# A ninth place for the chunks of x, and another order for h's low part, C's loads, the first loads and the last stores

### Which function is being tuned?

```python
w = weight[adapter_ids]                       # one of 8 weights (2048 x 2048) per batch
x = x + einsum('bsi,boi->bso', x, w)          # layer 0, x: 8 batches x 512 tokens x 2048
base_out = einsum('bti,oi->bto', x, W) + b    # layer 1: one weight for all batches
lora_h   = einsum('bti,bir->btr', x, A)       # A, Bm: rank 16, one pair per batch
lora_out = einsum('btr,bro->bto', lora_h, Bm)
x = x + base_out + lora_out * 2.0
```

### What was edited?

x gets nine places in SBUF (`x_rows`), in turn, so that chunk c+1 of the next batch is loaded when chunk c of this one is used up, where it was chunk c. The unused tensor ahead of it shrinks by as much. The first loads all go on SyncE's queue, x's chunks in between w's two halves, the second row of ids and the bias after them; GpSimd waits for the chunk before the last. The low part of the last h is made ahead of stage two's sums, and TensorE waits for it at the third tile of step 1; h's last store moves from tile 8 to 10, the wait for it to 17, and C's first loads are given out one by one (`C_LOADS`). The stores of the last step's two C tiles leave from SyncE and ScalarE.

```diff
@@ -87,6 +87,7 @@
     BM = 3
     SPLITS = 2
     LOW = 4 * Q * 4
+    XS = XC + 1
 
     def scratch(name, shape):
         return nc.dram_tensor(name, shape, F32, kind="Internal").ap()
@@ -105,6 +106,12 @@
 
         return sum(x1_writes(i) for i in range(n % 2, n + 1, 2))
 
+    def x_rows(b, c):
+
+
+        place = (b * XC + c + XC - 1) % XS
+        return slice(place * KX, (place + 1) * KX)
+
     def xc_sums(until):
         return sum(HAS_SUM[s % INNER] for s in range(until))
 
@@ -135,8 +142,8 @@
                 return first.enter_context(nc.sbuf_tensor(name, shape, dt))
 
             q_raw = [sb1(f"q_raw{i}", [P, 2, HALF, P]) for i in range(3)]
-            sb1("q_rest", [P, 1920])
-            x_raw = sb1("x_raw", [P, KT, TOK])
+            sb1("q_rest", [P, 1920 - KX * TOK])
+            x_raw = sb1("x_raw", [P, XS * KX, TOK])
             w_raw = [sb1(f"w_raw{s}", [P, KT, P]) for s in range(2)]
             w_hi = [sb1("w_hi0", [P, KT, P], F32R)]
             x_hi = sb1("x_hi", [P, KT, TOK], F32R)
@@ -176,7 +183,8 @@
             c_sum = [c0, c1, c2, c3]
         bank_y, bank_x = banks[0:4], banks[4:8]
 
-        ids_loaded = sem("ids_loaded")
+        ids0_loaded = sem("ids0_loaded")
+        ids1_loaded = sem("ids1_loaded")
         bias_loaded = sem("bias_loaded")
         w_loaded = [[sem(f"w_loaded{s}_{part}") for part in range(PARTS)] for s in range(2)]
         w_hi_done = sem("w_hi_done")
@@ -217,6 +225,8 @@
         low_rank_done = sem("low_rank_done")
         low_rank_added = sem("low_rank_added")
         c_loaded = [[sem(f"c_loaded{q}_{i}") for i in range(4)] for q in range(4)]
+        y0_last = sem("y0_last")
+        y2_last = sem("y2_last")
         y_stored = [[sem(f"y_stored{q}_{i}") for i in range(4)] for q in range(4)]
         term_done = sem("term_done")
         xc_hi_done = sem("xc_hi_done")
@@ -242,6 +252,14 @@
         def piece(u, which):
             return q_raw[u % 3][:, which // 2, which % 2 * Q:(which % 2 + 1) * Q]
 
+        def place_of(group, quad, i):
+
+            return group * 4 + quad % 2 * 2 + i % 2, quad // 2 * HALF + i // 2 * Q
+
+
+        C_LOADS = {6: (0, 0), 8: (0, 3), 11: (0, 1), 13: (0, 2), 18: (1, 0), 20: (1, 2), 22: (1, 1), 24: (1, 3),
+                   26: (2, 0), 28: (2, 2), 30: (2, 1), 32: (2, 3)}
+
 
         q_store = [[(0, 0), (6, 1), (5, 3)], [(1, 3), (4, 2)], [(2, 0)], [(3, 1)]]
         Q_STORES = [3, 5, 6, 7]
@@ -250,12 +268,14 @@
 
         @block.sync
         def _(sp):
-            sp.dma_start(ids_sb[:, 0, :], ids0).then_inc(ids_loaded, 16)
-            sp.dma_start(ids_sb[:, 1, :], ids1).then_inc(ids_loaded, 16)
+            def load_x_first(c):
+                sp.dma_start(x_raw[:, x_rows(0, c)], xT[0, c]).then_inc(x_first[c], 16)
+
+
+            sp.dma_start(ids_sb[:, 0, :], ids0).then_inc(ids0_loaded, 16)
             for c in range(2):
-                sp.dma_start(x_raw[:, c * KX:(c + 1) * KX], xT[0, c]).then_inc(x_first[c], 16)
-            sp.dma_start(bias_sb[:], bias).then_inc(bias_loaded, 16)
-            sp.wait_ge(ids_loaded, 32)
+                load_x_first(c)
+            sp.wait_ge(ids0_loaded, 16)
             for b in range(NB):
                 adapter = sp.value_load(ids_sb[0:1, 0, b:b + 1], min_val=0, max_val=ADAPTERS - 1)
                 for t in range(NT):
@@ -267,6 +287,12 @@
                         ks = slice(part * KP, (part + 1) * KP)
                         sp.dma_start(w_raw[s][:, ks], w0T[bass.ds(adapter, 1), t, :, ks]
                                      .rearrange("a p k o -> (a p) k o")).then_inc(w_loaded[s][part], 16)
+                        if n == 0:
+                            for c in ((2, 3), range(4, XC))[part]:
+                                load_x_first(c)
+                    if n == 1:
+                        sp.dma_start(ids_sb[:, 1, :], ids1).then_inc(ids1_loaded, 16)
+                        sp.dma_start(bias_sb[:], bias).then_inc(bias_loaded, 16)
 
             def load_bm(i):
                 b, o = low_rank_place(i)[0:2]
@@ -277,6 +303,8 @@
                 sp.dma_start(hm[:].bitcast(F32), hs[low_rank_place(i)[0]]).then_inc(hm_loaded, 16)
 
             sp.wait_ge(q_stored, UNITS * INNER * 16)
+
+            sp.wait_ge(x1_sum, TILES - NT + KX)
             for s in range(SEQ):
                 for m in range(Q):
                     n = s * Q + m
@@ -299,10 +327,17 @@
                             sp.wait_ge(h_stored, NB * 16)
                             load_hm(i + 1)
 
+
+            b, t = place_of(SEQ // PER_GROUP - 1, 0, INNER_INTO[INNER - 1])
+            for m in range(Q):
+                sp.wait_ge(acc_free, (SEQ - 1) * Q + m + 1)
+                sp.dma_start(yT[b, t + m], c0[:, INNER_INTO[INNER - 1], m]).then_inc(y0_last, 16)
+            sp.wait_ge(y0_last, Q * 16)
+
         @block.gpsimd
         def _(pool):
             def load_x(b, c):
-                pool.dma_start(x_raw[:, c * KX:(c + 1) * KX], xT[b, c]).then_inc(x_loaded[c], 16)
+                pool.dma_start(x_raw[:, x_rows(b, c)], xT[b, c]).then_inc(x_loaded[c], 16)
 
             def load_a(b):
                 slot = pool.value_load(ids_sb[0:1, 1, b:b + 1], min_val=0, max_val=SLOTS - 1)
@@ -351,10 +386,6 @@
                     source = xss[group, B_SUM[o], right, row:row + Q]
                 pool.dma_start(xq[q][:], source.rearrange("t p n -> p t n")).then_inc(xq_loaded[q], 16)
 
-            def place_of(group, quad, i):
-
-                return group * 4 + quad % 2 * 2 + i % 2, quad // 2 * HALF + i // 2 * Q
-
             def load_c(group, quad, i):
                 b, t = place_of(group, quad, i)
                 pool.dma_start(c_sum[quad][:, i], x1s[b, t:t + Q].rearrange("t p n -> p t n")
@@ -366,11 +397,11 @@
                 pool.tensor_tensor(w[:, 1], w[:, 1].bitcast(F32), w[:, 0].bitcast(F32), ALU.subtract
                                    ).then_inc(wl_ready, 1)
 
-            for c in range(2, XC):
-                pool.dma_start(x_raw[:, c * KX:(c + 1) * KX], xT[0, c]).then_inc(x_first[c], 16)
-            pool.wait_ge(ids_loaded, 32)
+            pool.wait_ge(ids1_loaded, 16)
+            pool.wait_ge(x_first[XC - 2], 16)
             load_a(0)
             load_q(0)
+            load_x(1, 0)
             negatives = 0
             for b in range(NB):
                 for t in range(NT):
@@ -389,8 +420,11 @@
                         pool.wait_ge(x1_neg_done, negatives)
                         pool.dma_start(xss[b // 4, i, b % 2, t % HALF], x1_neg[s][:],
                                        accum_op=ALU.add).then_inc(x1_stored[s], 16)
-                    if b < NB - 1 and t % KX == KX - 1:
-                        load_x(b + 1, t // KX)
+                    if t % KX == KX - 1:
+
+                        next_b, next_c = divmod(b * XC + t // KX + XS, XC)
+                        if next_b < NB:
+                            load_x(next_b, next_c)
                     if t in (0, 6):
                         load_b(b, t // 6)
                     if t in (4, 10):
@@ -435,19 +469,16 @@
                         pool.wait_ge(xc_ready, (s + 2) * SPLITS)
                         for q in ((1, 3), (0,), (2,))[j - 3]:
                             load_xq(outer + 1, q)
-                if n == 5:
-                    for i in (0, 3, 1, 2):
-                        load_c(0, 0, i)
-                if n == 8:
-
+                if n == 10:
                     store_h(NB - 1)
+                if n == 17:
+
                     pool.wait_ge(h_stored, NB * 16)
                     pool.wait_ge(b_stored, NB * 2 * 16)
                     for i in range(2):
                         pool.wait_ge(x1_stored[i], x1_stores(TILES - 2 + i) * 16)
-                if n in (9, 13):
-                    for i in (0, 2, 1, 3):
-                        load_c(0, (1, 2)[n // 13], i)
+                if n in C_LOADS:
+                    load_c(0, *C_LOADS[n])
                 if step == 1 and s >= 1:
 
 
@@ -467,15 +498,10 @@
                                     pool.wait_ge(acc_free, (done + 1) * Q)
                                     pool.dma_start(yT[b, t:t + Q].rearrange("t p n -> p t n"), c_sum[quad][:, i]
                                                    ).then_inc(y_stored[quad][i], 16)
-                                if not load and done == SEQ - 1:
-                                    for m in range(Q):
-                                        pool.wait_ge(acc_free, done * Q + m + 1)
-                                        pool.dma_start(yT[b, t + m], c_sum[quad][:, i, m]
-                                                       ).then_inc(y_stored[quad][i], 16)
             for quad in range(4):
                 for i in range(4):
                     last = LAST[quad] == OUTER - 1 and INNER_LAST[i] == INNER - 1
-                    pool.wait_ge(y_stored[quad][i], (1 + (Q if last else 1)) * 16)
+                    pool.wait_ge(y_stored[quad][i], (1 if last else 2) * 16)
 
         @block.scalar
```

(22 more changed lines are left out.)

### Where does the old version spend its time?

One profiled execution on the slowest core, in us unless ns is written; L12 is line 12 of the kernel. 1 busy time (PEld: TensorE's weight loads), 2 busy tenths in 40 slices (PEclk: granted clock), 3 DMA queues, 4 the chain that ended last, 5 costly groups with the idle time before them and its releaser, 6 DMA issues.

```text
span 2668.5 us, 30970 instructions
## 1 busy us (share of the span) xinstructions
PE 2573.8 (96%) x11232; PEld 2118.8 (79%) x11232; DVE 1664.3 (62%) x1880; ACT 876.2 (33%) x1157; POOL 1247.3 (47%) x1484
## 2 busy tenths in 40 slices
PE   7999999989989999999989989999999999999998
PEld 6887878878878878878878868888888788788776
DVE  5454445444454354453433357899898887999996
ACT  3232232232232242232322324333333333333332
POOL 3333424434434343333322455555666665555665
PEclk9999999999999999999999989999999999999999
DMA  9888888999988878878967894554577955443665
GB/s 336 295 295 269 298 278 262 300 262 290 297 244 308 251 266 321 271 242 264 273 167 194 207 360 148 174 170 163 180 248 262 369 203 172 156 144 131 231 224 192
DMA packets 238155, 648.03 MB, mean 243 GB/s; under 512 B 30132, under 2 KB 46516, under 8 KB 238004
## 3 DMA queue, kind: packets, MB, share of 16 engines
q0 software_dynamic: 124672, 397.48, 46.0%
q1 hardware_dynamic: 113332, 248.57, 28.6%
HBM read 433.07 MB, written 212.86 MB: 242 GB/s over the span
## 4 chain that ended last, share of the span: by engine, by line
PE 86%; DMA 6%; DVE 5%; POOL 1%; issue 1%; ACT 1%; SPq 0%; DVEq 0%; ACTq 0%
PE bank L783 16%; PE bank L785 16%; PE bank L784 16%; PE bank L812 12%; PE bank L814 12%; PE bank L816 12%; DMA x_raw<-xT 3%; DVE x_lo L604 2%; DMA bm<-bs 1%; PE bank L768 1%; PE bank L830 1%; PE bank L769 1%; DVE w_lo L598 1%; DMA wl<-w1s 1%; DVE xc L682 1%
## 5 line engine op out<-in xcount | busy, mean ns | idle before, releaser
L783 PE MATMUL bank<-x_hi,w_hi 128*128 128x512 f32 x2048 | 802.4, 392 | 60.8 <-DVE x_lo L604 60.8
L366 POOL TENSOR_TENSOR wl<-wl 128x512 fp32r<-128x512 f32 x392 | 587.1, 1518 | 459.0 <-ACT wl L532 444.5
L784 PE MATMUL bank<-x_lo,w_hi 128*128 128x512 f32 x2048 | 801.0, 391 | 0.0
L785 PE MATMUL bank<-x_hi,w_lo 128*128 128x512 f32 x2048 | 800.8, 391 | 0.0
L812 PE MATMUL bank<-xc,wl 128*128 128x512 f32 x1568 | 614.9, 392 | 20.4 <-DVE h_mix L617 8.4
L814 PE MATMUL bank<-xc,wl 128*128 128x512 f32 x1568 | 612.2, 390 | 0.0
L816 PE MATMUL bank<-xc,wl 128*128 128x512 f32 x1568 | 611.9, 390 | 0.0
L486 ACT ACTIVATE w_hi<-w_raw 128x1024 fp32r<-128x1024 f32 x256 | 257.5, 1052 | 972.0 <-PE bank L785 961.3
L703 DVE TENSOR_TENSOR x_raw<-bank,x_raw 128x512 f32<-128x512 f32 x128 | 88.5, 691 | 690.3 <-PE bank L785 639.7
L783 PEld LDWEIGHTS bank<-x_hi,w_hi 128*128 128x128 f32 x2048 | 387.0, 189 | 144.0 <-DVE x_lo L604 47.3
L785 PEld LDWEIGHTS bank<-x_hi,w_lo 128*128 128x128 f32 x2048 | 387.0, 189 | 80.9
(11 more groups left out here) (47 smaller groups left out, 1674.4 us busy)
## 6 DMA issues: line engine op xcount, KB each, us to landing
w_raw<-w0T SPq DMA_DIRECT2D x256, 512.0 KB, 7.9
wl<-w1s SPq DMA_DIRECT2D x392, 256.0 KB, 2.7
xss<-x_raw POOLq DMA_DIRECT2D x256, 256.0 KB, 4.2
w1s<-q_raw POOLq DMA_DIRECT2D x196, 256.0 KB, 7.2
q_raw<-w1T POOLq DMA_DIRECT2D x96, 512.0 KB, 9.8
xq<-xss POOLq DMA_DIRECT2D x40, 1024.0 KB, 7.1
x1s<-x_raw POOLq DMA_DIRECT2D x128, 256.0 KB, 2.9
c<-x1s POOLq DMA_DIRECT2D x32, 1024.0 KB, 13.3
```

Source lines behind the costliest of these rows:

```text
L366: pool.tensor_tensor(w[:, 1], w[:, 1].bitcast(F32), w[:, 0].bitcast(F32), ALU.subtract).then_inc(wl_ready, 1)
L783: pe.matmul(sums[s][:], w_hi[s][:, k, :], x_hi[:, k, :], start=(k == 0), stop=False)
L784: pe.matmul(sums[s][:], w_hi[s][:, k, :], x_lo[:, k, :], start=False, stop=False)
L785: mm = pe.matmul(sums[s][:], w_lo[s][:, k, :], x_hi[:, k, :], start=False, stop=(k == KT - 1))
```

### How fast was the old version?

| what | value |
|---|---|
| time, median of 3 | 2672.59 us (2669.78 to 2679.78) |
| profiled execution | 2670.25 us, span 2668.5 us |
| TensorE busy | 2573.8 us, 96% of the span, 11232 matmuls |
| VectorE, ScalarE, GpSimd busy | 62%, 33%, 47% |
| mean granted clock of TensorE | 0.988 |
| DMA | 648 MB, mean 243 GB/s |

### What did the forecast say?

TensorE, busy 96% of the span, was taken to set the time, its few waits being what can be won. Boundaries 44, clock 11, stage change 10 and start 3 made 68 us, less 3 for denser transfers: 2607 us, range 2592 to 2628.

### Did it help?

| | before | after |
|---|---|---|
| median | 2671.19 us (4 runs, 2669.73 to 2679.78) | 2598.09 us (4 runs, 2593.26 to 2601.44) |
| profiled span | 2668.5 us | 2597.8 us |
| mean granted clock | 0.988 | 0.998 |

The account below looks back on a forecast made before the run.

Parts of the forecast that it names:

- The wait for x's last chunk at each batch boundary: End of the first seven batches: TensorE's waits for x's last chunk, 44.4 us, all expected to go.
- What stays ahead of that chunk: Batch boundary: ScalarE and VectorE work of some 5 us after the tile, against about 9 us of matmuls.
- The low clock behind each wait: Behind seven boundaries: 11.8 us ran at clock 0.86, a loss of 1.65 us each, about 11 us to win.
- The stage change: Change of stages: two waits and 4 us of low clock, of which 10 of these 20 us were counted as gain.
- The 8.4 us wait on h's low part: Change of stages: TensorE's wait for h's low part, 8.4 us, should go.
- the 4.7 us wait on wl: Change of stages: most of the 7.5 us behind GpSimd's wait for the store of h should go.
- the first load of C: Change of stages: it still holds VectorE for 14 us, so only 10 of 20 us were counted.
- The start: Start: w's first half took 8.92 us sharing queues with all of x; with two chunks ahead, 3 us less.
- The last stores: End of the kernel: the changed last stores were given nothing.
- Denser transfers: Stage one: transfers get denser, so 3 us were taken off the gain.
- The rival of the forecast: Stage one: overlapping transfers make w's loads late, 10 us a batch, giving back all, 2685 us; chance of slower 0.02.

### Why was the prediction right, and where its sizes were off?

The forecast was 2607 us for a kernel that then took 2598. Its reasoning, step by step:

**The wait for x's last chunk at each batch boundary is the main cause: right, and in size.** In the kernel before, the last chunk of the next batch could be loaded only after VectorE had added the old one to the batch's last tile. The load (8.1 to 11.9 us at the seven boundaries) plus 1.1 us of ScalarE and 1.2 of VectorE came out 4.7 to 8.8 us after TensorE had used up the other seven chunks, 44.3 us in seven boundaries. With nothing but the nine places and the earlier loads put into it, the kernel before took 2615.6 us instead of 2672.7; with the loads issued one chunk later again, the kernel after took 2658.2 instead of 2598.1. That is the main cause of the measured 73 us: a load that had to wait for its own place, seven times.

**What stays ahead of that chunk fits under TensorE's matmuls: right.** It was put at some 5 us behind the tile against about 9 us of matmuls. In the kernel after, ScalarE starts its first operation behind the last tile of the first batch at 194.16 us, and the chunk's low part is ready at 200.04 (198.82 + 1.22), 5.9 us later. TensorE needs it after seven chunks of six matmuls and two for h, 44 matmuls at 0.227 us or 10.0 us, so about 4 us are to spare. Hence the whole wait went, and TensorE stands idle for nothing between the first and the last tile's sum.

**The low clock behind each wait was to cost about 11 us: right, it was 11.6; 2.2 us more came from stopping and starting.** Behind the first boundary of the kernel before, 11 matmuls took 4 us at a granted clock of 0.58, and the next 18 took 3.8 us at 1.00. The slow ones start 0.43 us apart, which is 512 columns at 1.2 GHz, the later ones 0.23. With the waits filled by 168 added matmuls whose results are not used, no matmul behind a boundary was slow and the kernel took 2660.0 us instead of 2672.7 in spite of them; by its trace the clock was worth 11.6 us. The busy time that the nine places alone took away is 13.8 us: each stop and start of TensorE also costs 0.31 us that the profile counts as busy, for which the forecast had no term. The price of one wait varies: 6 to 13 slow matmuls, 1.3 to 2.6 us. The forecast took the first boundary's loss seven times; the first six cost 1.3 to 1.7 us each and the last 2.6, so that the sum came out nearly right is in part luck. The Trainium skill, "TensorE: Matmul & The Clock Gate", section "What's actually happening", says that the default state is throttled and activity releases it: by that, filling the wait must keep the clock, and the trace agrees (1.00 behind the filled wait). The same page of the Trainium skill, section "Wait — 56ns, not 53.3ns?", gives 426.7 ns start to start at the low clock and 215.7 ns at the high one for 512 columns; the matmuls at 0.43 us here agree, and those at the high level take 0.227 us, 5% more.

**The stage change was to give 10 us: 6.3 by the traces of the two kernels, and its size is not settled.** The 8.4 us wait on h's low part went, as said. But other waits grew. The kernel before had these beside those on h and wl:

```profile
PE bank L812 <- DVE xc L682: 4.1, 7, 1.4
PE bank L830 <- DMA bm<-bs: 2.8, 4, 0.9
```

Those on xc, the operands of stage two made from x, grew by 2.8 us (to 6.9) and those on the low-rank weights bm by 2.0 (to 4.8), while those on wl, the weights of stage two, fell by 1.8 (7.5 to 5.7): TensorE's idle time there fell by 5.4 us, the last stores left out, and its busy time by 0.9. The forecast expected the 4.7 us wait on wl to go with GpSimd's wait for the store of h. That step failed: the longest wait on wl is still 4.2 us. TensorE's chain now runs through a load of wl that took 12.8 us, while four loads of C (4 MB) were on the queues:

```profile
1469.83 12.78 DMA wl<-w1s
```

So GpSimd's wait for the store was not the only thing that held it. The forecast also let the first load of C hold VectorE for 14 us. That load took 14.0 us, but VectorE had other work under it and stood idle for 6.3 us of it in the kernel before, 4.0 in the kernel after. With the old stage change put back into the kernel after, it took 2609.9 us, 11.8 more, which fits the forecast better than the 6.3 do; but traces of kernels with the same code there differ by up to 5.5 us, so no run here tells 6 from 10.

**The start was to give 3 us: it gave 4.3, in this pair of traces.** w's first half landed 4.73 us after its issue instead of 8.92, and TensorE began 4.95 us earlier (11.48 against 16.43):

```profile
3.13 4.73 DMA w_raw<-w0T
```

Nine of its first matmuls stood 0.43 us or more apart, against six before, so that its 48th, the last of the first tile, started 4.3 us earlier (24.19 against 28.54). VectorE's sum of that tile comes only 3.1 us earlier, because VectorE was still at the low part of the low-rank weights A, whose load was issued at 21.67 us, behind most of x, instead of at 5.09. TensorE did not wait for the sum; it ran five matmuls of the next tile meanwhile. The numbers of slow matmuls vary whatever the start: the two other kernels with the old start had 9 and 12 and came to the 48th at 29.2 and 29.4 us, the two others with the new one had 12 each and came to it at 25.6 and 25.7. So the start is worth 2.9 to 5.2 us, by which traces are compared.

**The last stores were given nothing: wrong by 1 to 2 us.** From VectorE's last pair of additions to the end the kernel before took 10.7 us (2657.76 to 2668.5), with 2.67 us of GpSimd issuing five stores one after another in it; after, with the stores on SyncE's and ScalarE's queues, 8.8 us (2589.03 to 2597.8), 2.0 less. The other traces with the old stores had 10.3 and 9.6 us, those with the new ones 8.8.

**Denser transfers were to cost 3 us: no such cost.** The DMA share of stage one rose from 0.86 to 0.89, w's loads landed in 7.9 us at the median before and after, and TensorE never waited for them. The rival of the forecast, w late in every batch and a time of 2685 us, did not come about. (Its own numbers, 10 us a batch on top of 2607, give 2677 for seven batches and 2687 for eight.)

By the traces of the two kernels the sum is 44.3 (waits) + 11.6 (clock) + 2.2 (stops and starts) + 6.3 (stage change) + 4.3 (start) + 2.0 (last stores) = 70.7 us, the whole difference of the profiled spans. The medians differ by 73.1 us, and the runs of the kernel after by 8 us among themselves. The forecast's 65 us (68 less 3) lacked the 3 that the transfers did not cost, the 2.2 and 2.0 for which it had no term, 1.3 of the start and 0.9 of waits and clock, and had 3.7 too much for the stage change; that these partly cancel is luck.

### What carries over to other kernels?

When one buffer holds the whole of an operand that is replaced piece by piece, the last piece's load can't start until the very end, and one more place can be enough to move it off the path, as it was here; look for a short row of waits with the same releaser, one at each outer iteration, and for a load issued after the last use in the chain. Price such a wait with the slow matmuls behind it: here a wait of 6.3 us on average cost 8.3 us in all. When many small waits stand near one another, as at a stage change, taking one away lets the next show, so count a part of it only.

### What did the runs show of the hardware?

- In the kernel before, the granted clock fell after waits of 4.7 us as well as after those of 8.8 us, and in the kernel after behind the wait of 4.2 us on wl (12 matmuls 0.43 us apart); with the waits filled by added matmuls up to a rest of 0.33 to 1.74 us, it stayed at 1.00 behind all seven.
- The length of the wait did not set its price: behind the four waits of 4.7 to 4.9 us in the kernel before 6 to 8 matmuls were slow, behind four of 4.4 to 4.5 us in the kernel after with its loads issued one chunk later 7 to 12.
- At the start the granted clock is recorded as 1.00 while the first matmuls stand 0.43 us apart, in the kernel before and after. The matmuls' own spacing tells it there, the clock column doesn't.
- C's 32 loads of 1 MB landed in 9.7 us at the median instead of 13.3. The first four were given out together in both kernels and landed in 13 to 22 us in both; of the next twelve, which the change gives out one by one, the median fell from 14.4 to 7.8 us.
